# Early columns loaded at once, four row buffers, and the low parts of the gate and up weights on VectorE, in a mixture-of-experts kernel

### What is the reference?

```python
def _L0_attn_ref(x, W1, b1, W2, b2, W3, b3, A):
    delta = jax.nn.softplus(x @ W1.T + b1)
    Bm = x @ W2.T + b2
    Cm = x @ W3.T + b3
    dB = jnp.einsum('bld,bln->bldn', delta, Bm)
    h = x[..., None] * dB
    y = jnp.einsum('bln,bldn->bld', Cm, h)
    return y

def _L0_ffn_ref(x, router_kernel_DE, kernel_gating_EDF, kernel_up_EDF, kernel_down_EFD):
    logits_BSE = jnp.einsum('BSD,DE->BSE', x, router_kernel_DE)
    probs_BSE = jax.nn.softmax(logits_BSE)
    weights_BSK, indices_BSK = jax.lax.top_k(probs_BSE, 2)
    norm_weights_BSK = jax.nn.softmax(weights_BSK, axis=-1)
    one_hot_BSKE = jax.nn.one_hot(indices_BSK, num_classes=8)
    full_weights_BSE = jnp.sum(one_hot_BSKE * norm_weights_BSK[..., None], axis=2)
    gating = jnp.einsum('BSD,EDF->BSEF', x, kernel_gating_EDF)
    up = jnp.einsum('BSD,EDF->BSEF', x, kernel_up_EDF)
    down = jnp.einsum('BSEF,EFD->BSED', jax.nn.silu(gating) * up, kernel_down_EFD)
    return jnp.einsum('BSED,BSE->BSD', down, full_weights_BSE)

x = x + _L0_attn_ref(layernorm(x), W1, b1, W2, b2, W3, b3, A)
x = x + _L0_ffn_ref(layernorm(x), router, gating, up, down)
```

### What was edited?

Seven pairs of x (p = 0 to 6) are loaded with the first weights, into places of their own: p = 0 to 3 where the last expert's high gate and up weights come later, p = 4 beside the tile buffers; their statistics are taken in three batches ahead of slot 0. In the early slots the rows have four buffers (two, the tile buffer xg, and a place over h). VectorE makes the low parts of the gate and up weights, in two pieces per expert, and the schedule of weight splits is another. The gate and up loads go from ScalarE's queue to SyncE's. The order of the early work on TensorE and ScalarE changes with it. SLOTS grows by one: 120 tiles instead of 116 are worked in slots, 15 instead of 19 after them, and the pad copies are spread over four turns.

```diff
-SLOTS = PAIRS + 3
+SLOTS = PAIRS + 4
+EARLY = FROM + 1
+HELD = 5
+PIECES = 2
+BATCHES = ((0, 1), (1, 3), (3, EARLY))
...
+    at[0] = start - 4 * GU
+    x_early = place("x_early", [P, HELD - 1, G, D], f32)
...
+    x_last = place("x_last", [P, G, D], f32)
...
+    rows_early = place("rows_early", [P, G, ROW], f32)
...
-            gate_ups = {-1: (0, 1)}.get(s, (s + 2,) if s >= 0 else ())
-            downs = {4: (4, 5), 5: (6, 7)}.get(s, (s,) if s >= 0 else ())
+        def x_of(p):
+            return x_early[:, p] if p < HELD - 1 else x_last[:] if p == HELD - 1 else x[:, p % 3]
+        def rows_of(p):
+            return xg[:] if p == 2 else rows_early[:] if p == 3 else rows[:, p % 2]
+        gate_ups_in = {-1: (0, 1), 0: (2, 3, 4), 1: (5,), 2: (6,), 4: (7,)}
+        downs_in = {-1: (0, 1), 1: (2, 3), 2: (4,), 3: (5,), 4: (6,), 5: (7,)}
+        gate_up_lows_in = {0: (0, 1), 1: (2, 3), 2: (4,), 3: (5, 6), 5: (7,)}
+        lows_in = {0: (0, 1), 1: (2,), 2: (3,), 3: (4,), 4: (5,), 5: (6, 7)}
...
+        def rows_free(p):
+            if p < 2:
+                return None
+            return (dummies, 32) if p == 2 else (bz_lo, 2) if p == 3 else landed(p - 4 if p < FROM else p - 2)
...
                 load_x(1)
                 load_x(2)
+                load_gate_up(0)
+                for p in range(3, EARLY):
+                    load_x(p)
+                load_gate_up(1)
                 load_down(0)
                 load_down(1)
...
+                for e in range(2, E):
+                    load_gate_up(e)
+                load_x(EARLY)
...
-                    if i == 2 and measures and s >= 1:
+                    if i == 2 and measures and s >= FROM:
                         eng.wait_ge(xn2, G * s)
-                        eng.wait_ge(x2_stored[(s - 1) % 3], 16 * ((s - 1) // 3 + 1))
+                        eng.wait_ge(*x2_out(s - 1))
                         load_x(s + 2)
...
-                    if s == SLOTS - 2 and i == 3:
+                    if s == PAIRS + 1 and i == 3:
                         eng.wait_ge(dummies, 32)
-                        pads(0, E // 2)
-                    if s == SLOTS - 1 and i == 0:
-                        pads(E // 2, E)
+                        pads(0, 2)
+                    if s == PAIRS + 2 and i < 3:
+                        pads(2 * i + 2, 2 * i + 4)
...
+                for s in range(FROM):
+                    if s == FROM - 1:
+                        load_tile(0)
+                        load_tile(1)
+                    for e in lows_in[s]:
+                        store_down(e)
+                    store_x2(s)
+                    for e in lows_in[s]:
+                        if e + 2 < E:
+                            load_down(e + 2)
+                load_tile(2)
...
-                def lower_weights(e):
-                    for part in range(4):
-                        cols = slice(part * GU // 4, (part + 1) * GU // 4)
-                        eng.wait_ge(gu_hi, 2 * e + part // 2 + 1)
-                        eng.tensor_tensor(gate_up_lo[:, e, cols], gate_up_raw[:, e, cols],
-                                          gate_up_hi[:, e, cols].bitcast(f32), ALU.subtract).then_inc(gu_lo, 1)
...
+                for s in range(-1, FROM):
+                    if s >= 2:
+                        number(s - 2)
+                        scatter(s - 2, 0)
+                        scatter(s - 2, 1)
+                wait_apart(*landed(3))
                 keep(0)
...
-                for e in range(E):
-                    eng.dma_start(gate_up_raw[:, e], gate_up_in[e]).then_inc(raw_in[e], 16)
...
+                        if e == E - 1:
+                            for p in range(HELD - 1):
+                                eng.wait_ge(*x2_out(p))
...
                     if p >= 2:
-                        eng.wait_ge(*landed(p - 2))
+                        eng.wait_ge(*rows_free(p))
                     for c in range(G):
-                        A.activation(rows[:, p % 2, c, 0:D], x[:, p % 3, c], ACT.Identity,
+                        A.activation(rows_of(p)[:, c, 0:D], x_of(p)[:, c], ACT.Identity,
...
+                high_x(0)
+                eng.wait_ge(*x2_out(HELD - 1))
                 high_x(1)
+                A.preload_act_table_set("silu_and_others")
+                eng.wait_ge(*landed(3))
                 silu(0)
...
+                def lower_weights(e):
+                    for part in range(PIECES):
+                        cols = slice(part * GU // PIECES, (part + 1) * GU // PIECES)
+                        eng.wait_ge(gu_hi, PIECES * e + part + 1)
+                        V.tensor_tensor(gate_up_lo[:, e, cols], gate_up_raw[:, e, cols],
+                                        gate_up_hi[:, e, cols].bitcast(f32), ALU.subtract).then_inc(gu_lo, 1)
...
+                    for e in lows_in[s]:
+                        lower_down(e)
+                    for e in gate_up_lows_in.get(s, ()):
+                        lower_weights(e)
+                    if s == FROM - 2:
+                        tables(s)
+                    summed = dot(s)
+                    gated(s, summed)
+                    residual(s)
```

More of the change, by code:

```diff
@@ L82, in moe_program @@
     yt = place("yt", [P, 2, D], f32)
+    h_at = at[0]
+    h = place("h", [P, F], f32)
+    idw = place("idw", [P, 8, 1 + E], i32)
     end = at[0]
@@ L89, in moe_program @@
     sp_odd = place("sp_odd", [P, G, D], f32)
-    assert at[0] == end
+    assert at[0] == h_at
+    rows_early = place("rows_early", [P, G, ROW], f32)
+    assert at[0] <= end
+    at[0] = end
     xg = place("xg", [P, 2, ROW], f32)
-    idw = place("idw", [P, 8, 1 + E], i32)
     wz = place("wz", [P, DC, NZ], f32)
@@ L112, in moe_program @@
     shift = place("shift", [P, 2, G], f32)
+    stats_e = place("stats_e", [P, EARLY, G, 6], f32)
+    mv_e = place("mv_e", [P, EARLY, G, 2], f32)
+    nw_e = place("nw_e", [P, 2, EARLY, G], f32)
+    y0_e = place("y0_e", [P, EARLY, G], f32)
+    rstd_e = place("rstd_e", [P, EARLY, G], f32)
+    shift_e = place("shift_e", [P, EARLY, G], f32)
     cc = place("cc", [P, G, N], f32)
@@ L217, in moe_program @@
         x2_stored = [sem(f"x2_stored{i}") for i in range(3)]
+        early_in = [sem(f"early_in{i}") for i in range(HELD)]
+        early_stored = [sem(f"early_stored{i}") for i in range(HELD)]
+        stats_e_done = sem("stats_e_done")
         stats1 = sem("stats1")
@@ L473, in number @@
                     if p >= 2:
-                        wait_apart(*landed(p - 2))
-                    eng.tensor_copy(rows[:, p % 2, :, ID].bitcast(i32), ids[:, G * p:G * p + G]).then_inc(ids_in, 1)
+                        wait_apart(*rows_free(p))
+                    eng.tensor_copy(rows_of(p)[:, :, ID].bitcast(i32), ids[:, G * p:G * p + G]).then_inc(ids_in, 1)
                 def scatter(p, k):
@@ L480, in scatter @@
                         wait_apart(ids_in, p + 1)
+                        if p >= 2:
+                            wait_apart(*landed(p - 2))
                     for c in range(G):
@@ L483, in scatter @@
                             sorted_rows, bass.IndirectOffsetOnAxis(pos[:, p % 2, k, c:c + 1], 0),
-                            rows[:, p % 2, c, :], None).then_inc(scattered[p % 2], 16)
+                            rows_of(p)[:, c, :], None).then_inc(scattered[p % 2], 16)
                 eng.wait_ge(consts, 8)
@@ L489, in slot @@
                     measures, enters, first, second, third = stages(s)
-                    if t is None and i == 0:
-                        for e in split_in(s)[0]:
-                            lower_weights(e)
                     if t is not None and t + 1 < TILES:
@@ L509, in slot @@
                         scatter(s - 2, i - 2)
-                for s in range(-2, FROM):
-                    for i in range(TURNS):
-                        slot(s, i, None)
+                for s in range(-1, FROM):
[4 more added lines that the diff above has]
+                wait_apart(*landed(3))
                 keep(0)
@@ L548, in rsqrt, with rsqrt_early @@
                     A.activation(y0[:, which], ln[:, which], ACT.Exp, scale=-0.5).then_inc(done, 1)
-                def norm_x(s):
-                    if merged(s):
+                def rsqrt_early(batch):
+                    w = slice(*BATCHES[batch])
+                    eng.wait_ge(stats_e_done, batch + 1)
+                    own.mark(A.activation(rstd_e[:, w], mv_e[:, w, :, 1], ACT.Ln, bias=EPS))
+                    own.wait()
+                    A.activation(y0_e[:, w], rstd_e[:, w], ACT.Exp, scale=-0.5).then_inc(rs1, 1)
+                def norm_x(s):
+                    p = s + 1
+                    if p < EARLY:
+                        eng.wait_ge(norm1, 1 + sum(p >= last for first, last in BATCHES))
+                        scales, shifts = rstd_e[:, p], shift_e[:, p]
+                    else:
                         eng.wait_ge(norm12, s - FROM + 1)
-                    else:
```

(138 more changed lines are left out.)

67 lines of the change are left out of this document (23 added, 44 removed).

### What did one profiled run look like?

The page is one execution under the profiler, slowest core; times in us unless marked ns, Lnnn a source line. Parts: engine busy times, 40 slices in busy tenths (PEclk is TensorE's granted clock), DMA queues, the critical chain, the costliest instruction groups (busy, mean ns, idle before and its releaser), DMA issues.

```text
span 935.1 us, 20327 instructions
## 1 busy us (share of the span) xinstructions
PE 820.1 (88%) x5010; PEld 717.0 (77%) x5010; DVE 530.3 (57%) x2113; ACT 531.4 (57%) x1086; POOL 418.2 (45%) x481
## 2 busy tenths in 40 slices
PE   2543349999999999999999999999999999799993
PEld 1432238888888888888888888888888888688882
DVE  3654646666666666666666666666666654333331
ACT  3655516666666666666666666666666654334431
POOL 4644533444444444444444444444444445423332
PEclk9565559999999999999999999999999999999998
DMA  9433444676677776777777777777767677667763
GB/s 372 157 132 118 136 151 114 177 175 169 181 177 176 182 180 178 180 183 181 182 178 183 176 182 180 182 181 181 182 168 177 157 180 177 159 180 158 165 160 67
DMA packets 78080, 160.70 MB, mean 172 GB/s; under 512 B 10258, under 2 KB 45076, under 8 KB 76820
## 3 DMA queue, kind: packets, MB, share of 16 engines
q1 hardware_dynamic: 51236, 115.94, 42.3%
q0 software_dynamic: 25584, 35.08, 21.1%
q10 hardware_dynamic: 1152, 8.39, 2.2%
HBM read 111.46 MB, written 49.00 MB: 172 GB/s over the span
## 4 chain that ended last, share of the span: by engine, by line
PE 67%; DMA 10%; ACT 8%; issue 5%; DVE 5%; POOL 2%; SPq 2%; ACTq 0%; POOLq 0%; DVEq 0%
PE gate L1179 6%; PE ybank L1203 6%; PE ybank L1199 6%; PE ybank L1198 6%; PE gate L1180 6%; PE gate L1181 6%; PE up L1179 5%; PE up L1181 5%; PE up L1180 5%; DMA out<-yt,idw 5%; PE hx L1188 5%; PE z L1114 3%; PE hx L1164 3%; PE routing L1145 2%; POOL sorted_rows L482 2%
## 5 line engine op out<-in xcount | busy, mean ns | idle before, releaser
L469 POOL DMA_INDIRECT out<-yt,idw x135 | 213.0, 1578 | 401.6 <-ACT yt L639 263.8
L929 DVE TENSOR_TENSOR h<-h,up 128x512 f32<-128x512 f32 x135 | 92.8, 687 | 202.4 <-ACT h L626 197.0
L626 ACT ACTIVATE h<-gate 128x512 f32<-128x512 f32 x135 | 80.8, 599 | 189.4 <-PE hx L1188 185.8
L482 POOL DMA_INDIRECT sorted_rows<-rows,pos x128 | 128.6, 1004 | 48.2 <-issue 40.5
L1198 PE MATMUL ybank<-down_hi,ht 128*128 x540 | 145.2, 302 | 1.6 <-DVE ht L933 1.6
L1199 PE MATMUL ybank<-down_hi,ht 128*128 x540 | 134.0, 281 | 0.0
L631 ACT ACTIVATE ht<-hx 128x512 fp32r<-128x512 f32 x135 | 80.6, 597 | 89.8 <-PE ybank L1203 89.8
L1179 PE MATMUL gate<-gate_up_hi,xg_t 128*128 x270 | 122.3, 453 | 9.0 <-ACT h L626 6.8
L933 DVE TENSOR_TENSOR ht<-hx,ht 128x512 fp32r<-128x512 f32 x135 | 92.8, 688 | 38.3 <-ACT ht L631 36.7
L1180 PE MATMUL gate<-gate_up_lo,xg_t 128*128 x270 | 107.0, 396 | 0.0
L1181 PE MATMUL gate<-gate_up_hi,xg_t 128*128 x270 | 106.9, 396 | 0.0
(11 more groups left out here) (148 smaller groups left out, 1593.6 us busy)
## 6 DMA issues: line engine op xcount, KB each, us to landing
dlo<-down_low SPq DMA_DIRECT2D x135, 512.0 KB, 4.2
xg<-sorted_rows SPq DMA_DIRECT2D x135, 132.5 KB, 2.7
gate_up_raw<-gate_up_in ACTq DMA_DIRECT2D x8, 1024.0 KB, 14.6
x<-x_in SPq DMA_DIRECT2D x32, 256.0 KB, 4.2
out<-x SPq DMA_DIRECT2D x32, 256.0 KB, 4.9
down_raw<-down_in SPq DMA_DIRECT2D x8, 512.0 KB, 4.4
down_low<-dlo SPq DMA_DIRECT2D x8, 512.0 KB, 3.4
out<-yt,idw POOLq DMA_INDIRECT x135, 4.0
```

The lines of the kernel that those rows point to most:

```text
L469: eng.indirect_dma_start(out, bass.IndirectOffsetOnAxis(idw[:, k % 8, 0:1].bitcast(u32), 0), yt[:, k % 2], None, compute_op=ALU.add).then_ ...
L482: eng.indirect_dma_start(sorted_rows, bass.IndirectOffsetOnAxis(pos[:, p % 2, k, c:c + 1], 0), rows[:, p % 2, c, :], None).then_inc(scatte ...
L626: A.activation(h[:], gate, ACT.Silu).then_inc(act_done, 1)
L929: V.tensor_tensor(h[:], h[:], up, ALU.mult).then_inc(h_done, 1)
```

### How long did it take before?

| what | value |
|---|---|
| median of three runs | 936.97 us (936.56 to 937.4) |
| the profiled execution: its time, its span | 937.15 us, 935.1 us |
| TensorE busy, whole span | 820.1 us (88%) |
| TensorE, VectorE, ScalarE, GpSimd busy, 60 to 80 us | 8.13, 9.62, 8.77, 10.52 us |
| the same, 80 to 100 us | 10.20, 11.50, 9.71, 9.70 us |
| TensorE, VectorE, ScalarE, GpSimd busy, 180 to 860 us | 666.03, 412.77, 416.92, 313.15 us |
| TensorE's granted clock, 20 to 140 us; 180 to 860 us | 0.54 to 0.59; 1.00 |
| x sums (L865) of slots 4 and 5 begin | 98.26, 119.02 us |
| first gate matmul of the tiles (L1179) | 133.04 us |
| first pad copy's issue; landing of the last | 799.67, 815.1 us |
| next tile's transposes after it (L1164) | 817.47 us |
| last down matmuls (L1203) begin | 910.66 us |

### What did the forecast say?

TensorE was taken to bound the 135 expert tiles, standing idle in the early slots and in a hole near 810 us. The sum was 937 - 24 - 8 = 905 us, with 891 to 919 as the range.

### What happened to the run time?

Change in run time: -3.6%.

| | before | after |
|---|---|---|
| median | 937.18 us (936.56 to 939.12, 4 runs) | 903.88 us (900.36 to 908.34, 4 runs) |
| profiled execution: time, span | 937.15, 935.1 us | 900.36, 898.4 us |
| first gate matmul of the tiles | 133.04 us | 103.50 us |
| x sums of slots 0 to 5 begin | 28.2, 45.6, 60.4, 80.3, 98.3, 119.0 us | 28.5, 49.3, 60.4, 73.8, 84.7, 97.0 us |
| fourth add to the output from the end, the last that waits for TensorE's work | 913.27 us | 876.55 us |

The ratio is 0.9644 with a 95% interval of [0.9591, 0.9697]. The profiled execution of after is the fastest of its four, so stages are compared between the traces, and whole times by the medians. Between the traces the end comes 913.27 - 876.55 = 36.7 us sooner: 133.04 - 103.50 = 29.5 us of that lie ahead of the first gate matmul, and 7.2 us behind it.

The account below looks back on a forecast made before the run.

Parts of the forecast that it names:

- The loop that the prediction named: Early slots: each x load waits for scatter, landing, second norm, load and statistics, one load following another after 19.9 us.
- 24 us in the early slots: Early stage up to the first gate matmul: seven pairs loaded ahead and four row buffers, 24 us saved in sum.
- 8 us at the pad copies: Near 810 us: two pad copies in each of four turns, pads needed one slot later, 8 us saved.
- Slots of about 14 us: Early slots: expected to take about 14 us each, set by VectorE's work in order.
- the first slot would be no faster: Early slots: first slot no faster, with VectorE making the low parts of four experts by the second.
- 3 to 4 us more work in each slot: Early slots: VectorE, busy about 10 us of a 20 us slot, gets 3 to 4 us more.
- VectorE pays for the low parts: Early slots: eight experts' low parts on VectorE, each twice 1.218 us, cost 19.5 us.
- GpSimd's 41.9 us were not on the chain: Early slots: GpSimd loses 41.9 us of work, claimed not to be on the chain.
- that relief: Early slots: the end of GpSimd's work relieves a few VectorE operations that ran slowly beside it; no size given.
- From the last early x sum to the first gate matmul: End of the early slots: earlier tile loads shorten this 13 us, though the first SiLU now waits for a scatter.
- The hole: Near 810 us: pad copies queue ahead of the next tile's load; TensorE 6.8 us idle, about 1.5 us slow matmuls.
- The middle: Stretch of the kernel bound by TensorE: should not change.

### Why was the prediction right?

The forecast was 905 us, and 903.88 us were measured, against 937.18 us before. The loop that the prediction named was there and was cut, but the nearness of the sum is partly luck. Of the two savings, 24 us in the early slots came out too low and 8 us at the pad copies too high. The traces, 36.7 us apart, show 29.5 us in the early part; the medians are 33.3 us apart.

- **The main cause: a loop between x loads and scattered rows was cut.** In the kernel before, from slot 3 on, an x load waited for the second norm, the norm for the landing of an earlier scatter, and the scatter for the statistics of the x loaded before; the early slots took 15 to 21 us. The first gate matmul of the tiles came at 133.0 us, after the change at 103.5. With the x loads late again and only that, it came at 116.7 us; with two row buffers as well, at 118.6; and with VectorE finishing the rows after the gated sum as well, at 130.1 us, where the waits for landings were back (14.1 us, and 7.8 in the kernel before). So 13.2 us hang on the early loads, about 1.5 to 2 on the row buffers, and 11.5 on an order of VectorE's work, measured with the other two undone. The 11.5 us are from the trace of a slow execution; by the ratios to the kernel before it is some 8 us. The last 3.0 us up to 133.0 were not taken apart.
- **The sum of the early part, 24 us, was 29.5.** I credited the early loads and four row buffers together with nearly the whole of it. That step was wrong: the buffers bring 1.5 us alone, and the order of the rows and the gated sum on VectorE, which I had in the diff and put no price on, is worth 8 to 11.5 us when the loop is otherwise closed. It works only together with something else: the kernel before with nothing but the new order stood at 133.5 us, no gain. The likely partner is the low parts, which the one kernel makes on VectorE and the other on GpSimd. That pair alone was not run. By place, the five slots from the first early x sum to the last gave 90.86 - 68.44 = 22.4 us, and the stretch behind them 7.5 us, of which the sum had only about 2.
- **Slots of about 14 us.** Their mean was 68.44 / 5 = 13.7 us, but that is luck: four took 11.1, 13.4, 10.9 and 12.2 us, and slot 1 took 20.8, with 10 us of waiting for down weights whose buffer's store landed 15.8 us after its issue among the weight loads. I had said only that the first slot would be no faster, and had not seen this wait. I had also given VectorE 3 to 4 us more work in each slot. It was busy 51.2 us in the five slots before and 53.0 after, 0.4 us more in each, though 14 us of low parts were new. Half of the statistics had moved ahead of the slots, and the step of the gated sum that ran beside GpSimd took 4.4 us in all instead of 9.9.
- **VectorE pays for the low parts: 19.5 us forecast, 18.6 measured. GpSimd's 41.9 us were not on the chain: only half true.** With the low parts back on GpSimd and all else changed, the first gate matmul came 3.4 us later, though VectorE had 18.6 us less to do, and the whole time, 903.09 us, could not be told from 903.88. VectorE's x sum took 2.7 and 5.6 us beside GpSimd's work and 0.69 us alone. I had granted that relief a few operations; it is worth the whole price. And in the kernel before with the new order it was beside GpSimd's low part that VectorE's small operations took 1 us and more, so that the rows were finished no sooner.
- **From the last early x sum to the first gate matmul: 14.0 us before, 6.5 after.** I put this down to tile loads that come earlier in the queue. With them put back behind the stores it was still 7.5 us, so that explains 1.0 of 7.5. The kernel with its loop closed again (late x loads, two row buffers, rows finished last), down weights' low parts still ahead of the gated sum, also took 7.5 us. Before, two low parts of 2.4 us together came after the x sum, and the tile load waited in the queue behind their stores; that fits the rest, and was not tried alone.
- **The pads, 8 us forecast.** The slot count and the spread pads alone gave 929.96 us against 935.22, 5.3 us (1.4 to 5.3 by the interval), and 7 us between the traces: TensorE's wait for the next tile fell from 6.8 to 1.3 us and the clock stayed at 1.00, where it had been 0.88 with gate matmuls of 0.43 us. The hole was as I read it, and its worth in the whole time less than I put on it.
- **The middle did not change**, as forecast: from the first gate matmul to the last x sum of the slots it took 741.78 - 133.04 = 608.7 us before and 711.47 - 103.50 = 608.0 after.

### What carries over to other kernels?

When one loop runs through several buffers and engines, list every link (load, statistics, rows, scatter, landing, norm) and ask of each part of a change which link it opens; parts that look like details, such as which of two works an engine does first, can be worth more than the buffers, and nothing at all while another link holds. Price work moved between VectorE and GpSimd by what the two do to each other, not by busy time alone. Here the bulk load delayed the store behind it in one queue, and from a second queue it delayed the small loads in the first: with the weights in a queue of their own the first gate matmul came 7.1 us later. Try first with the things needed first at the head of one queue.

### What did the hardware show?

- VectorE's operations with two inputs in SBUF ran many times longer beside GpSimd's subtraction: the 128x512 x sum took 5.62 us instead of 0.69, from 85.19 us to 0.56 us after the end of two GpSimd pieces at 90.25. The statistics, with one such input, kept 0.75 us for two, and the gated sum's first step, with one input in PSUM, kept 0.68 us. The Trainium skill, page SBUF — State Buffer, section Who interferes with whom, states this: a VectorE instruction with two SBUF inputs contends with a GpSimd instruction that reads SBUF. The trace agrees. The same page of the Trainium skill also says that issue order decides who blocks; that the trace does not bear out, as far as its starts can be trusted on GpSimd: VectorE's x sum began 0.42 us before GpSimd's first piece at 85.61 us and was the one that got long.
- GpSimd's own pieces of 128x1024 took a median of 2.36 us (2.33 to 3.37), and VectorE made the same in 1.22 us.
- The profiled run after had TensorE's clock at 1.00 up to 60 us, where the one with two row buffers had 0.59 from 20 us on; their first gate matmuls came 1.5 us apart (103.5 and 105.0). So TensorE's clock in this stretch, where it is not the bound, can have moved the first gate matmul by little: the 1.5 us hold the row buffers' effect too.
